# Leaving out doubled pairs of a banded convolution, and multiplying two of its blocks in one VectorE call

## The edit

The group at distance 4 holds each pair twice (i with i + 4, and i + 4 with i). Its first 32 columns are no longer convolved: the matrix products write columns 32 to 319 of a bank, 288 instead of 320. The products themselves are still made with all 320 columns. The four banks become one PSUM tensor, so that VectorE multiplies two banks in one call. The call for the first role is split in two, one for channel groups 1 to 3, and one for the group at distance 4, read twice. A call of `multiply_q` covers blocks 0 and 1 or blocks 2 and 3 (`half`), and `z_ready` counts such pairs. VectorE's program is put in a new order: the multiplication of blocks 0 and 1 of head 0 stands behind the scales of g, that of blocks 2 and 3 behind the rounding of g; for head 1, blocks 0 and 1 stand behind the largest centred token, blocks 2 and 3 behind the folds of head 0.

```diff
+    SKIP = HALF * B
...
-        ps_y = [stack.enter_context(nc.psum_tensor(f"ps_y{i}", [P, L], F32)) for i in range(LB)]
+        ps_y_all = stack.enter_context(nc.psum_tensor("ps_y", [P, LB * L], F32))
+        ps_y = [ps_y_all[:, lb * L:(lb + 1) * L] for lb in range(LB)]
...
-                        pe.wait_ge(z_ready, 2 * LB * t + head * LB + lb - LB + 1)
+                        pe.wait_ge(z_ready, LB * t + 2 * head + lb // 2 - 1)
                     for mb in range(lb + 1):
                         at = (LB - 1 - (lb - mb)) * P
-                        last = nc.tensor.matmul(ps_y[lb][:, 0:NPR], band[p][:, head, at:at + P],
-                                                prod[p][:, mb, head, :], start=(mb == 0), stop=(mb == lb))
+                        last = nc.tensor.matmul(ps_y[lb][:, SKIP:NPR], band[p][:, head, at:at + P],
+                                                prod[p][:, mb, head, SKIP:], start=(mb == 0), stop=(mb == lb))
                     last.then_inc(conv_ready, 1)
...
-            def multiply_q(j, p, head, blocks, parts=range(2), prepare=False, first=False):
+            def multiply_q(j, p, head, half, parts=range(2), prepare=False, first=False):
...
-                for lb in blocks:
-                    at = (head * LB + lb) * ZS
-                    q_at = (lb * 2 + head) * EXT
-                    if 0 in parts:
-                        if head == 0 and lb == 0:
-                            dve.wait_ge(q_t_ready, t + 1)
-                        dve.wait_ge(conv_ready, 2 * LB * t + head * LB + lb + 1)
-                        v.tensor_tensor(view(z, at, [[CH8, HALF], [1, CH8]]),
-                                        view(ps_y[lb], 0, [[CH8, HALF], [1, CH8]]),
-                                        view(q_ext[p], q_at, [[B, HALF], [1, CH8]]), ALU.mult)
-                    if 1 in parts:
-                        v.tensor_tensor(view(z, at + HALF * CH8, [[ROW + B, HALF], [1, CH8]]),
-                                        view(ps_y[lb], CH8, [[CH8, HALF], [1, CH8]]),
-                                        view(q_ext[p], q_at + HALF * B, [[0, HALF], [1, CH8]]),
-                                        ALU.mult).then_inc(z_ready, 1)
+                at = (head * LB + 2 * half) * ZS
+                q_at = (4 * half + head) * EXT
+                y_at = 2 * half * L
+                if 0 in parts:
+                    if head == 0 and half == 0:
+                        dve.wait_ge(q_t_ready, t + 1)
+                    dve.wait_ge(conv_ready, 2 * LB * t + head * LB + 2 * half + 2)
+                    v.tensor_tensor(view(z, at + CH8, [[ZS, 2], [CH8, HALF - 1], [1, CH8]]),
+                                    view(ps_y_all, y_at + CH8, [[L, 2], [CH8, HALF - 1], [1, CH8]]),
+                                    view(q_ext[p], q_at + B, [[2 * EXT, 2], [B, HALF - 1], [1, CH8]]), ALU.mult)
+                    v.tensor_tensor(view(z, at, [[ZS, 2], [SKIP, 2], [1, SKIP]]),
+                                    view(ps_y_all, y_at + SKIP, [[L, 2], [0, 2], [1, SKIP]]),
+                                    view(q_ext[p], q_at, [[2 * EXT, 2], [SKIP, 2], [1, SKIP]]), ALU.mult)
+                if 1 in parts:
+                    v.tensor_tensor(view(z, at + HALF * CH8, [[ZS, 2], [ROW + B, HALF], [1, CH8]]),
+                                    view(ps_y_all, y_at + CH8, [[L, 2], [CH8, HALF], [1, CH8]]),
+                                    view(q_ext[p], q_at + HALF * B, [[2 * EXT, 2], [0, HALF], [1, CH8]]),
+                                    ALU.mult).then_inc(z_ready, 1)
...
+                if second:
+                    largest_of_g(*two_)
+                if start == 0:
+                    sum_weights(1)
+                if second:
+                    scale_g(*two_)
                 if convolve:
-                    multiply_q(*now, 0, range(0, 1), prepare=prepare)
+                    multiply_q(*now, 0, 0, prepare=prepare)
                 if prepare and start > 0:
                     mean1(*nxt)
-                if second:
-                    largest_of_g(*two_)
-                if prepare and start > 0:
                     variance1(*nxt)
-                if start == 0:
-                    sum_weights(1)
-                if second:
-                    scale_g(*two_)
-                if convolve:
-                    multiply_q(*now, 0, range(1, 2))
...
-                if convolve:
-                    multiply_q(*now, 0, range(2, 3))
...
                 if convolve and start != 1:
-                    multiply_q(*now, 0, range(3, LB), parts=range(0, 1))
+                    multiply_q(*now, 0, 1, parts=range(0, 1))
                 if first and start != 1:
                     stats2(*one)
                 if convolve and start != 1:
-                    multiply_q(*now, 0, range(3, LB), parts=range(1, 2), first=first)
+                    multiply_q(*now, 0, 1, parts=range(1, 2), first=first)
...
-                if convolve:
-                    multiply_q(*now, 1, range(0, 1))
                 if first and start != 1:
                     largest_centred(*one)
                 if first:
-                    multiply_q(*now, 1, range(1, 2), parts=range(0, 1))
+                    multiply_q(*now, 1, 0, parts=range(0, 1))
                     largest_of_tokens(*one)
-                    multiply_q(*now, 1, range(1, 2), parts=range(1, 2))
+                    multiply_q(*now, 1, 0, parts=range(1, 2))
...
-                if convolve:
-                    multiply_q(*now, 1, range(2, 3))
...
                 if convolve:
-                    multiply_q(*now, 1, range(3, LB))
+                    multiply_q(*now, 1, 1)
```

More of the change, by code:

```diff
@@ L638, in drain @@
                 last.then_inc(xq_turned, 1)
-                pe.wait_ge(z_ready, 2 * LB * (t + 1))
+                pe.wait_ge(z_ready, LB * (t + 1))
                 pe.wait_ge(xq_t_ready, t + 1)
@@ L691, in place_q @@
                 if reuse:
-                    act.wait_ge(z_ready, 2 * LB * (t - 1))
+                    act.wait_ge(z_ready, LB * (t - 1))
                 (dst, src), (dst_wrapped, src_wrapped) = extended(q_ext[p])
@@ L886, in fold_last @@
                 t = 2 * j + p
-                pool.wait_ge(z_ready, 2 * LB * t + LB)
+                pool.wait_ge(z_ready, LB * t + 2)
                 pool.wait_ge(attn_ready, 2 * t - 1)
@@ L1037, in fold @@
+                if 1 in parts:
[3 more added lines that the diff above has]
+                                    ALU.mult).then_inc(z_ready, 1)
             def fold(j, p, head, reuse):
                 t = 2 * j + p
-                dve.wait_ge(z_ready, 2 * LB * t + (head + 1) * LB)
+                dve.wait_ge(z_ready, LB * t + 2 * head + 2)
@@ L1254, in iteration @@
                     dve.wait_ge(z_cleared, 2)
-                if convolve:
-                    multiply_q(*now, 0, range(0, 1), prepare=prepare)
-                if prepare and start > 0:
-                    mean1(*nxt)
                 if second:
                     largest_of_g(*two_)
-                if prepare and start > 0:
-                    variance1(*nxt)
                 if start == 0:
@@ L1267, in iteration @@
                 if convolve:
-                    multiply_q(*now, 0, range(1, 2))
+                    multiply_q(*now, 0, 0, prepare=prepare)
+                if prepare and start > 0:
+                    mean1(*nxt)
+                    variance1(*nxt)
                 if start == 1:
@@ L1285, in iteration @@
                 if start == 1:
-                    multiply_q(*now, 0, range(3, LB))
+                    multiply_q(*now, 0, 1)
                     place_weights(range(14, 16))
@@ L1324, in iteration @@
                 else:
-                    multiply_q(*now, 1, range(1, 2))
+                    multiply_q(*now, 1, 0)
                 if start == 0:
```

## The program it belongs to

```
x, ctx: (8, 256, 512) float32; ssm_kernel: (32, 512); w1: (2048, 512); w2: (512, 2048)

def xattn(k, v, q, ssm_kernel, D, head_dim=8):   # called with k = v = ctx, q = layernorm(x)
    kv  = einsum('bhil,bhjl->bijhl', k, v)        # all pairs (i, j) of the 8 rows of a head
    y   = causal convolution of kv with ssm_kernel along l (by FFT)
    out = y + kv * D
    return einsum('bijhl,bhil->bjhl', out, q)

x = x + xattn(ctx, ctx, layernorm(x), ssm_kernel, D)
x = x + ffn(layernorm(x))   # w1, exact gelu, w2; each linear layer: rms norm, tokens rounded
                            # to 8 bits by their largest value, weights sign(w) * mean|w|
```

## Where the time went without the edit

| | |
|---|---|
| median of 3 runs | 407.09 us (407.01 to 407.75) |
| profiled execution, its own time | 407.15 us |
| span of its trace | 405.4 us |
| granted TensorE clock, mean of the span | 0.983 of full speed |
| TensorE busy | 362.0 us (89%) |
| VectorE busy | 380.3 us (94%) |
| ScalarE busy | 254.8 us (63%) |
| GpSimd busy | 213.4 us (53%) |
| one tile in the loop (start of the same convolution block, 210.45 and 233.17 us) | 22.72 us |
| convolution (`ps_y`), matrix products | 640 calls, 188.3 us |
| multiplications with q (`z`) | 128 + 128 calls, 53.2 + 53.1 us |

### Its profile

How to read it: one execution, slowest core, us unless ns; L and a number is a source line. 1 busy time by engine, 2 the same in 40 slices (tenths; PEclk the granted TensorE clock), 3 DMA queues, 4 the chain that set the end, 5 groups by cost and what they waited for, 6 DMA issues and landing times.

```text
span 405.4 us, 6816 instructions
## 1 busy us (share of the span) xinstructions
PE 362.0 (89%) x1844; PEld 223.5 (55%) x1874; DVE 380.3 (94%) x859; ACT 254.8 (63%) x495; POOL 213.4 (53%) x235
## 2 busy tenths in 40 slices
PE   1796999998989899999989899999989899999394
PEld 0574657565655556565655556565655556575142
DVE  5899999999999999999999999999999999999873
ACT  2775967584848476574848475675848475665561
POOL 6501828284573739284663739283664738249300
PEclk9998899999999999999999999999999999999889
DMA  7769880221414130311313130311313110000002
GB/s 195 248 214 312 229 209 15 70 62 52 107 52 106 52 103 2 103 52 52 103 52 103 52 103 4 107 43 54 101 52 103 52 52 22 33 26 0 26 2 53
DMA packets 18020, 34.24 MB, mean 84 GB/s; under 512 B 2441, under 2 KB 2441, under 8 KB 18002
## 3 DMA queue, kind: packets, MB, share of 16 engines
q1 hardware_dynamic: 18002, 34.03, 29.5%
HBM read 29.73 MB, written 4.29 MB: 84 GB/s over the span
## 4 chain that ended last, share of the span: by engine, by line
PE 49%; DVE 29%; issue 12%; ACT 4%; DMA 2%; POOL 2%; SPq 0%; DVEq 0%; POOLq 0%
PE ps_y L449 20%; PE ps_f L489 9%; PE ps_f L517 8%; DVE gq L1162 7%; DVE z L1028 3%; DVE x L1060 3%; DVE z L1032 2%; PE ps_f L491 2%; DVE folded_head L1043 2%; DVE gmaxs L1133 2%; PE ps_t L421 2%; PE ps_b L504 2%; PE ps_t L432 1%; DMA gq_t<-in_L_ffn_w 1%; DVE folded_head L1044 1%
## 5 line engine op out<-in xcount | busy, mean ns | idle before, releaser
L449 PE MATMUL ps_y<-prod,band 128*128 128x320 f32 x640 | 188.3, 441 | 0.0
L449 PEld LDWEIGHTS ps_y<-prod,band 128*128 128x128 f32 x640 | 119.4, 193 | 43.6 <-issue 1.7
L882 POOL TENSOR_TENSOR prod<-c_ext 128x1024 f32<-128x1024 f32 x31 | 78.3, 2548 | 1.8 <-ACT c_ext L676 1.8
L1162 DVE TENSOR_SCALAR gq<-g 128x1024 bf16<-128x1024 f32 x28 | 62.6, 2238 | 0.0
L489 PE MATMUL ps_f<-w1s,xq_t 128*128 128x512 bf16 x225 | 60.8, 380 | 1.8 <-ACT xq_t L726 1.0
L909 POOL TENSOR_TENSOR folded_head<-folded_head 128x96 f32<-128x96 f32 x31 | 12.6, 407 | 91.5 <-DVE folded_head L1051 90.3
L1028 DVE TENSOR_TENSOR z<-ps_y,q_ext 128x256 f32<-128x256 f32 x128 | 53.2, 416 | 1.7 <-PE ps_y L449 1.1
L1032 DVE TENSOR_TENSOR z<-ps_y,q_ext 128x256 f32<-128x256 f32 x128 | 53.1, 415 | 0.5
L517 PE MATMUL ps_f<-w2s,gq_t 128*128 128x512 bf16 x210 | 52.2, 379 | 0.7
L747 ACT ACTIVATE g<-ps_f,unit 128x512 f32<-128x512 f32 x60 | 41.0, 683 | 9.5 <-PE ps_f L491 9.3
L772 ACT ACTIVATE g<-g,magic,to_int 128x1024 f32<-128x1024 f32 x29 | 34.5, 1235 | 19.2 <-DVE to_int L1102 19.2
(11 more groups left out here) (140 smaller groups left out, 556.0 us busy)
## 6 DMA issues: line engine op xcount, KB each, us to landing
band<-kern_reversed SPq DMA_DIRECT2D x32, 256.0 KB, 4.0
c_in<-in_ctx SPq DMA_DIRECT2D x16, 256.0 KB, 3.9
x_in<-in_x SPq DMA_DIRECT2D x16, 256.0 KB, 3.6
g<-in_L_ffn_w SPq DMA_DIRECT2D x8, 512.0 KB, 4.9
x_res<-in_x SPq DMA_DIRECT2D x16, 256.0 KB, 3.4
out<-y_out SPq DMA_DIRECT2D x16, 256.0 KB, 3.2
y_out<-in_L_ffn_w SPq DMA_DIRECT2D x4, 512.0 KB, 6.0
gq_t<-in_L_ffn_w SPq DMA_DIRECT2D x4, 512.0 KB, 6.6
```

Source lines behind the costliest of these rows:

```text
L449: last = nc.tensor.matmul(ps_y[lb][:, 0:NPR], band[p][:, head, at:at + P], prod[p][:, mb, head, :], start=(mb == 0), stop=(mb == lb))
L882: pe_.tensor_tensor(*products_of(p, half), ALU.mult).then_inc(prod_ready[half], 1)
L1162: v.tensor_scalar(gq[:, at], g[:, at], MAGIC, 127.0, ALU.subtract, ALU.min).then_inc(gq_ready, 1)
```

## Forecast, written ahead of the run

TensorE was taken to set a tile's end, with block 2 waiting for VectorE's roundings: 1.7 us later per tile, 22 us over 13 full tiles, perhaps 3 back, giving 428 us, range 404 to 438.

## On the chip

Run time went up by 14.2%.

The kernel after takes 465.81 us (median of 4 runs, 464.01 to 466.57) against 407.42 us before: a ratio of 1.142 (95% interval 1.138 to 1.147), 58 us slower. The prediction of 428 us (404 to 438) had the direction right and the size less than half.

The account below looks back on a forecast made before the run.

Parts of the forecast that it names:

- The wait: Block 2 of the second head starts only behind both roundings, at 231.5; tokens at 238.5 against 236.8, 1.7 us later per tile.
- the 3 us that the prediction took off for the first and last tiles: Whole kernel: of 22 us lost over 13 full tiles, perhaps 3 come back in the first and last tiles.
- The rounding: VectorE's rounding of g: first 0.7 us, free of GpSimd; second meets GpSimd's product started near 226.5, ends about 229.5.
- The other side: GpSimd's product starts late, second rounding slips ahead at 0.7 us, block 2 starts 2 us earlier: about 400 us; faster 0.13.
- the price of TensorE's work behind the wait: TensorE after 231.5: block 2 1.45 us, second turn of g 0.62, second product 1.67, before block 3.
- some 5 us of waiting: TensorE's chain, after the first head's blocks: it waits about 5 us for VectorE to quantise g.
- VectorE's share: VectorE's multiplication: three calls replace four, roughly 0.1 us gained per pair, by estimate.
- the 1.1 us a tile that the convolution was to save: TensorE's convolution with a tenth fewer columns: calls 0.24 us instead of 0.27, about 1.1 us less per tile.

## Looking back

### Why the prediction had the direction right and the size wrong

**The main cause.** The kernel takes 465.8 us instead of 407.4 because TensorE, in every full tile, stands still for 4.0 us until VectorE has multiplied the second pair of convolution blocks, a call that the change puts behind both roundings of g; during this stop its granted clock falls from 2.4 to 1.2 GHz, and most of the next 6.8 us of its work run at half speed. With the stop left as it is, but filled with seven products that nobody reads, the clock stayed at full and the kernel took 430.2 us: some 36 us are the clock, some 23 the wait. With the pair multiplied ahead of the roundings, and all else of the change kept, it took 406.0 us, the same as before.

**The wait: right.** The prediction followed block 2 of the second head behind the second rounding and put it at 231.5 us in a tile of the kernel before, 17.6 us behind the last tokens (213.93), with the next tokens 1.7 us later per tile. With the stop filled and the clock kept, block 2 starts 17.4 us behind the tokens (201.45 to 218.88), and a tile takes 24.4 us against 22.72, 1.7 us more. Over 13 tiles that is 22 us, and the run gave 23; the 3 us that the prediction took off for the first and last tiles did not show.

**The rounding: right.** The prediction read from the trace that a rounding of g takes 0.68 us alone and over 2 us beside GpSimd's products, and expected the first rounding to be free now and the second to be caught. The trace after has 0.69 and 2.75 us; with GpSimd's products held back until both were done, all 28 took 0.68 to 0.70 us, and the kernel 413.9 us. The Trainium skill, page "SBUF — State Buffer", section "Who interferes with whom", says that a VectorE instruction of this kind can contend with a GpSimd instruction for a shared pair of ports, and that whichever issues first has it for its whole length while the other waits. The trace after agrees: the second rounding starts 0.13 us behind GpSimd's first product (2.34 us) and ends 0.54 us after that product's end.

**The other side: close, but not the case.** The prediction's way to some 400 us was that the second rounding also slips in front of GpSimd's product. It missed that by 0.13 us. It would not have been enough by itself: with GpSimd's products held back and the rounding at 0.68 us TensorE still waited 1.9 us, and in 6 of the 13 full tiles the clock fell.

**The step that failed: the price of TensorE's work behind the wait.** Behind the wait the prediction added 1.45 us for block 2 of the second head, 0.62 for the second turn of g and 1.67 for products with w2, all from rows at full clock, 3.7 us. In the kernel after they took 6.8 us (233.65 to 240.46), and the 3 us more are the half clock. In 12 tiles that is some 35 us; with the stop filled and the clock kept the kernel was 35.6 us faster, nearly the whole distance of 38 us between 428 and 466. The sum named the wait and its length but took durations from a TensorE that, in the loop before, stood still for at most 0.6 us at a time for the roundings. The prediction had read some 5 us of waiting out of the chain there (226.0 to 231.0), but that is where the chain ran through VectorE; TensorE itself stood still for 1.08 us of them, and was at work on block 2 of the second head among others:

```profile
228.22 0.62 PE L504 MATMUL ps_b<-ident_bf,gq 128*128 128x128 bf16 x8 [0.61 <-DVE gq L1162]
228.68 1.83 PE L449 MATMUL ps_y<-prod,band 128*128 128x320 f32 x6
230.98 0.62 PE L504 MATMUL ps_b<-ident_bf,gq 128*128 128x128 bf16 x8 [0.47 <-DVE gq L1162]
```

That block is just what the change took out of the stretch, and so it turned a stretch with pauses into a stop of 4 us. No row that the prediction used was a price for work at half clock. The trace before has one, in its first tiles, where TensorE stops for 2.36 and 1.05 us and its granted clock is then 0.51 (36.60 to 43.30 us):

```profile
38.48 3.41 PE L449 MATMUL ps_y<-prod,band 128*128 128x320 f32 x6
```

In the loop six such calls took 1.83 us.

The Trainium skill, page "TensorE: Matmul & The Clock Gate", section "HAM oscillation — how this bites in real kernels", tells of a loop in which TensorE waits in each pass, falls to half its clock, and starts each next pass slow. This case's trace agrees, with a granted clock of 0.50 in the stretch behind the wait, and a fall in 12 of the 13 full tiles. There it was a wait for data from memory; here it was a signal of another engine.

**VectorE's share: right, and worth nothing.** The prediction gave the merged calls 0.1 us a pair of blocks, an estimate that named no rows. Three calls take 1.27 us from the first start to the next instruction (226.09 to 227.36); four stood about 0.34 us apart before, some 1.35 in all. Neither this nor the 1.1 us a tile that the convolution was to save moved the end: with the second pair multiplied ahead of the roundings, the chain is VectorE's for 55% of the span, TensorE waits 1.14 us a tile for the rounding, and the kernel takes as long as before.

### What to carry to other kernels

When a change makes calls coarser, write down for each block which signal the next engine takes it from, and what now stands in front of that signal in the other engine's program: here two blocks' worth of merging drew one multiplication behind a rounding that ends when a third engine lets it. When the sum has a new stop of TensorE in every pass, price the work behind the stop twice, at full clock and at half, and give the second case a chance; a price at half clock may stand in the first tiles of the trace before, as it did here. A stop that can't be avoided may be filled with work that nobody reads: here 3.6 us of it per tile made the kernel 36 us faster.

### What the runs showed of the hardware that was not expected

How long TensorE stood still did not decide by itself whether the clock fell. In the kernel after, 3.9 to 4.0 us of standing still brought half clock in 12 of 13 full tiles; in the kernel before with VectorE's program put in the new order and nothing else of the change (446.0 us), 3.0 to 3.2 us did so in 7 of 13, at 3.16 us once and not at another 3.16; in the kernel after with GpSimd's products held back until the roundings are done, 1.8 to 1.9 us did so in 6 of 13. The time of such a kernel depends on how many of its tiles lose the clock: in the last of these a tile took 24.0 us where the clock fell and 22.35 us where it did not.
